# Fewer and wider rope passes, rounding on VectorE, and the context values placed by DMA one block earlier

### Which function is being tuned?

```python
x = x + xattn0(layernorm(x), ctx, mask)              # softmax over 64 context tokens, one head
x = x + mxfp4_ffn(layernorm(x))                      # weights rounded to FP4 in blocks of 32, GELU
x = x + xattn1(layernorm(x), ctx)                    # 16 query heads, 4 key/value heads, head size 128
x = x + int5_ffn(layernorm(x))                       # weights in blocks of 64, best of 16 scales
# x is 8 x 256 x 256, ctx is 8 x 64 x 256, float32
def xattn1(x, h):
    q, k, v = rms_norm(x @ wq) * q_w, rms_norm(x @ wk) * k_w, x @ wv
    k_ctx, v_ctx = rms_norm(h @ wk_ctx) * k_w, h @ wv_ctx
    q = q * cos + rotate_half(q) * sin               # rotate_half: concat(-x2, x1)
    k = k * cos + rotate_half(k) * sin
    p = softmax(q @ concat(k_ctx, k).T / sqrt(128) + causal)
    return (p @ concat(v_ctx, v)) @ wo
# int5: per block base = max|w| / 15; of 16 shrunken scales the one of least error;
# w = clip(round(w / scale), -15, 15) * scale
```

### What does the change do?

The two tables for rope, `cosw` and `sinw`, become one table `ropew` whose sine half is stored with its halves swapped. VectorE multiplies q (and k) by both in one pass, and GpSimd, which adds the two products, reads the second with its halves swapped. `vc` becomes a buffer of the whole program; its memory serves the first block as the staging buffer of the weights, and SyncE fills it (zeros and context values) by DMA at the end of the first block. VectorE's two memsets at the opening of the second block go. The rounding of the int5 weights goes from GpSimd to VectorE; GpSimd's last normalisation adds the negated mean instead of subtracting the mean. Waits that other waits already imply are left out. The order of the calls on all engines is laid anew in the first block and around the loop's two ends (not shown; apart from the rounding, each engine has the same calls as before).

```diff
-        stage_f = local("stage_f", [P, 2, 2048], F32)
-        stage_o = stage_f[:].rearrange("p a n -> p (a n)").rearrange("p (k n) -> p k n", n=D)
+        vc = sb["vc"]
+        vc_mem = vc[:].rearrange("p t z b g d -> p (t z b g d)")
+        stage_f = vc_mem[:, 0:8192].bitcast(F32).rearrange("p (a n) -> p a n", a=2)
+        stage_o = stage_f.rearrange("p a n -> p (a n)").rearrange("p (k n) -> p k n", n=D)
         stage_q = stage_f
         stage_c = flat("xT_hi").rearrange("p (h i n) -> p h i n", h=DH, i=2)
         ctx_keys = flat("xT_lo")[0:T].rearrange("p (b d) -> p b d", b=NB)
-        wc_hi = local("wc_hi", [P, DH, NG, 2, HD], BF16)
-        wc_lo = local("wc_lo", [P, DH, NG, 2, HD], BF16)
+        wc_hi, wc_lo = (vc_mem[:, 8192 + i * 2048:10240 + i * 2048].rearrange("p (h g i d) -> p h g i d", h=DH, g=NG, i=2)
+                        for i in range(2))
+        ctx_hi, ctx_lo = (vc_mem[0:T, 12288 + i * 2048:14336 + i * 2048].rearrange("k (b d) -> k b d", b=NB)
...
+        zero = local("zero", [P, NG * HD // 2], BF16)
...
+            sp.wait_ge(piece_lo, len(PIECES))
+            sp.wait_ge(kv_act, len(UNITS))
+            sp.wait_ge(kv_dve, len(UNITS))
+            sp.wait_ge(read_out, NB)
+            sp.wait_ge(half_set, 2)
+            for half in range(2):
+                sp.dma_start(vc[(1 - half) * T:(2 - half) * T, half].rearrange("k z b (e g) d -> k (z b e) (g d)", e=2),
+                             zero[(1 - half) * T:(2 - half) * T].unsqueeze(1).to_broadcast([T, 4 * NB, NG * HD // 2])
+                             ).then_inc(sb["vc_set"], 16)
+                for z, src in enumerate((vf_hi, vf_lo)):
+                    for odd in range(2):
+                        sp.dma_start(vc[half * T:(half + 1) * T, half, z].rearrange("k (r b) g d -> k b r (g d)", b=2)[:, odd],
+                                     src[odd * T:(odd + 1) * T].rearrange("k r g d -> k r (g d)")
+                                     ).then_inc(sb["vc_ready"], 16)
...
@@ table(i)
-                nc.gpsimd.tensor_tensor(sb["cosw"][:, i], sb["rope"][:, 0], nrm, ALU.mult)
-                swapped = sb["norms"][:, i].rearrange("p (a h d) -> p a h d", a=1, h=2)[:, :, ::-1, :]
+                nc.gpsimd.tensor_tensor(sb["ropew"][:, 0, i], sb["rope"][:, 0], nrm, ALU.mult)
+                swapped = sb["rope"][:, 1].rearrange("p t (h d) -> p t h d", h=2)[:, :, ::-1, :]
                 for t in range(TT):
-                    last = nc.gpsimd.tensor_tensor(sb["sinw"][:, i, t].rearrange("p (h d) -> p h d", h=2),
-                                                   sb["rope"][:, 1, t].rearrange("p (h d) -> p h d", h=2),
-                                                   swapped[:, 0], ALU.mult)
+                    last = nc.gpsimd.tensor_tensor(sb["ropew"][:, 1, i, t].rearrange("p (h d) -> p h d", h=2),
+                                                   swapped[:, t], sb["norms"][:, i].rearrange("p (h d) -> p h d", h=2),
+                                                   ALU.mult)
                 last.then_inc(table_set, 1)
...
@@ project_q, project_kv
-                part(pe, q_squared, m)
                 part(pe, q_roped, m)
...
-                part(pe, kv_act, m)
                 part(pe, kv_dve, m)
...
@@ score(p, i)
-                pe.wait_ge(xq_lo, unit_at(g, b, 1) + 1)
-                for t in range(TT):
-                    pe.wait_ge(k_moved[t], 16 * (NG * b + g + 1))
+                if h % REP == 0:
+                    pe.wait_ge(xq_lo, unit_at(g, b, 1) + 1)
+                    for t in range(TT):
+                        pe.wait_ge(k_moved[t], 16 * (NG * b + g + 1))
...
@@ ScalarE: square_k, turn_q, values
-                part(act, q_scaled, m - 1)
...
-                part(act, scored, head(B - 1, 2 * g + 2, 0))
...
-                part(act, wo_done, NP * b + j - 1)
...
@@ GpSimd: rotate_q, turned_k
-                nc.gpsimd.tensor_tensor(rot[:, t, 0:REP], rc[:, 0:REP], rs[:, 0:REP], ALU.add
+                nc.gpsimd.tensor_tensor(halves(rot[:, t, 0:REP]), halves(roped[:, 0, 0:REP]),
+                                        halves(roped[:, 1, 0:REP])[:, :, ::-1, :], ALU.add
...
-                nc.gpsimd.tensor_tensor(rot[:, t, REP], rc[:, REP], rs[:, REP], ALU.add).then_inc(k_turned, 1)
+                nc.gpsimd.tensor_tensor(halves(rot[:, t, REP:]), halves(roped[:, 0, REP:]),
+                                        halves(roped[:, 1, REP:])[:, :, ::-1, :], ALU.add).then_inc(k_turned, 1)
...
@@ GpSimd: deviation, normed, deq_round
+                nc.gpsimd.tensor_scalar(nmean[:], mv[:, :, 0], -1.0, 1.0, ALU.mult, ALU.mult)
...
-                    last = nc.gpsimd.tensor_scalar(xn[:, t, :], X[:, GT * i + t, :], mv[:, t, 0:1], rstd[:, t:t + 1],
-                                                   ALU.subtract, ALU.mult)
+                    last = nc.gpsimd.tensor_scalar(xn[:, t, :], X[:, GT * i + t, :], nmean[:, t:t + 1], rstd[:, t:t + 1],
+                                                   ALU.add, ALU.mult)
                 last.then_inc(norm_done, 1)
-
-            def deq_round(q):
-                pool.wait_ge(deq_in, q + 1)
-                part(pool, deq_done, q - 1)
-                nc.gpsimd.tensor_scalar(tick[:, q % 2], unit[:, q % 2], MAGIC, MAGIC - QMAX, ALU.add, ALU.max
-                                        ).then_inc(deq_near, 1)
-                pool.wait_ge(deq_near, 2 * q + 1)
-                nc.gpsimd.tensor_scalar(whole[:, q % 2], tick[:, q % 2], MAGIC + QMAX, -MAGIC, ALU.min, ALU.add
-                                        ).then_inc(deq_near, 1)
 
...
@@ VectorE: rope, and the opening of its loop
-                cosw = sb["cosw"][:, kv, t].unsqueeze(1).to_broadcast([P, heads, HD])
-                nc.vector.tensor_tensor(rc[:, to], src, cosw, ALU.mult)
-
-                swapped = src.rearrange("p r (h d) -> p r h d", h=2)[:, :, ::-1, :]
-                sinw = sb["sinw"][:, kv, t].rearrange("p (a h d) -> p a h d", a=1, h=2
-                                                      ).to_broadcast([P, heads, 2, HD // 2])
-                return nc.vector.tensor_tensor(rs[:, to].rearrange("p r (h d) -> p r h d", h=2), swapped, sinw,
+
+                w = sb["ropew"][:, :, kv, t].unsqueeze(2).to_broadcast([P, 2, heads, HD])
+                return nc.vector.tensor_tensor(roped[:, :, to], src.unsqueeze(1).to_broadcast([P, 2, heads, HD]), w,
                                                ALU.mult)
...
-            nc.vector.memset(vc[T:P, 0], 0.0).then_inc(vc_set, 1)
...
-            nc.vector.memset(vc[0:T, 1], 0.0).then_inc(vc_set, 1)
...
@@ VectorE, after the loop, and GpSimd's calls
+            deq_round(0)
+            deq_round(1)
...
@@ SyncE, second block
-            for half in range(2):
-                for z, src in enumerate(("vf_hi", "vf_lo")):
-                    for odd in range(2):
-                        sp.dma_start(vc[half * T:(half + 1) * T, half, z].rearrange("k (r b) g d -> k b r (g d)", b=2)[:, odd],
-                                     sb[src][odd * T:(odd + 1) * T].rearrange("k r g d -> k r (g d)")
-                                     ).then_inc(vc_ready, 16)
-
```

More of the change, by code:

```diff
@@ L603, in _ @@
+            up(4, 3)
             down(4, 1)
+            turn(1, 6)
+            ctx_kv(4)
             up(5, 0)
+            down(4, 2)
             up(5, 1)
-            down(4, 2)
             down(4, 3)
[L608 to L611, removed]
             piece_rest(12)
             piece_rest(13)
+            up(5, 2)
+            down(5, 0)
+            turn_kt(4)
+            piece_rest(14)
+            up(5, 3)
+            down(5, 1)
@@ L970, in _ @@
-            gelu_high(5, 2)
-            gelu(5, 3)
-            turn(1, 6)
-            gelu_high(5, 3)
-            find_square(30)
-            find_square(31)
-            find_round(33)
+            find_round(33)
+            piece_low(14)
+            kt_high(4)
+            gelu_high(6, 0)
+            gelu(6, 1)
+            piece_low(15)
+            find_square(30)
+            find_round(34)
+            gelu_high(6, 1)
+            piece_low(16)
+            ctx_squares(5)
+            gelu(6, 2)
@@ L1554, in _ @@
-            find_total(26)
-            gelu_low(5, 1)
             find_distance(29)
+            gelu_low(5, 3)
+            stat(2, 1)
+            stat(2, 2)
             find_total(27)
+            kt_low(4)
+            find_distance(30)
+            stat(2, 3)
+            gelu_low(6, 0)
             find_total(28)
-            find_distance(30)
+            gelu_low(6, 1)
             find_distance(31)
+            ctx_rest(5)
+            ffn_add(5)
+            stat(2, 4)
             find_total(29)
-            attn_add(7)
+            find_total(30)
@@ L1824, in unit_of, with halves @@
             return n // 2 % NG, n // NP, n % 2
+        def halves(z):
+            return z.rearrange("p r (h d) -> p r h d", h=2)
         def unit_at(g, B, t):
@@ L2117, in _ @@
             down(1, 5)
```

(189 more changed lines are left out.)

1381 lines of the change are left out of this document (584 added, 797 removed).

### What did one profiled run look like?

The page is one execution under the profiler, slowest core; times in us unless marked ns, Lnnn a source line. Parts: engine busy times, 40 slices in busy tenths (PEclk is TensorE's granted clock), DMA queues, the critical chain, the costliest instruction groups (busy, mean ns, idle before and its releaser), DMA issues. The chain is left out here.

```text
span 886.9 us, 19482 instructions
## 1 busy us (share of the span) xinstructions
PE 723.6 (82%) x5915; PEld 519.3 (59%) x5980; DVE 776.1 (88%) x1794; ACT 715.0 (81%) x2233; POOL 496.6 (56%) x887
## 2 busy tenths in 40 slices
PE   2774796688627799999999999999997977767997
PEld 2333574455314577777777777777775756443765
DVE  4799889888898999999999999999998998645654
ACT  2562799999957999999999999999998966633442
POOL 5632550265438666666666666666657578987300
PEclk9685896899758999999999999999999999988999
DMA  9412000002041454454445445444453344500001
GB/s 252 161 48 95 1 1 1 1 6 91 0 86 19 72 82 82 81 84 86 78 89 84 82 86 78 90 78 87 82 77 75 67 84 107 96 1 1 24 25 48
DMA packets 171559, 59.68 MB, mean 67 GB/s; under 512 B 155584, under 2 KB 169152, under 8 KB 171200
## 3 DMA queue, kind: packets, MB, share of 16 engines
q1 hardware_dynamic: 168528, 55.68, 31.8%
q10 hardware_dynamic: 2928, 2.75, 1.1%
HBM read 16.46 MB, written 2.10 MB: 21 GB/s over the span
## 5 line engine op out<-in xcount | busy, mean ns | idle before, releaser
L2188 ACT ACTIVATE c_p_s<-c_p_s,c_nbias,c_qrms 128x192 f32<-128x192 f32 (+1 forms) x256 | 207.5, 1077 | 7.8 <-POOL c_nbias L2511 7.8
L2201 ACT ACTIVATE c_parts<-c_p_s,c_rinv 128x192 bf16<-128x192 f32 (+1 forms) x256 | 160.3, 1007 | 5.7 <-DVE c_rinv L2728 5.6
L2188 ACT ACTIVATION_READ_ACCUMULATOR c_p_s<-c_p_s,c_nbias,c_qrms 128x1 f32 x256 | 162.4, 742 | 0.0
L112 ACT ACTIVATE off<-off,back 128x512 f32<-128x512 f32 x128 | 128.8, 1033 | 5.1 <-DVE off L105 5.0
L98 ACT ACTIVATE near<-mag,fifteen 128x512 uint8<-128x512 f32 x128 | 127.8, 1023 | 2.2 <-PEq L137 2.2
L2160 ACT ACTIVATE c_junk<-c_p_q 128x128 bf16<-128x128 f32 x256 | 103.0, 837 | 10.6 <-PE c_p_q L1838 10.6
L2737 DVE SCALAR_TENSOR_TENSOR c_parts<-c_p_s,c_rinv,c_parts 128x192 bf16<-128x192 f32 (+1 forms) x256 | 111.2, 479 | 0.1
L2511 POOL TENSOR_TENSOR c_nbias<-c_smax,c_qrms 128x2 f32<-128x2 f32 x128 | 27.9, 218 | 129.2 <-DVE c_smax L2719 128.9
L1887 PE MATMUL c_p_s<-c_kT,c_qT_hi 128*128 128x128 bf16 (+1 forms) x512 | 99.4, 246 | 0.0
L2160 ACT ACTIVATION_READ_ACCUMULATOR c_junk<-c_p_q 128x1 f32 x256 | 96.9, 765 | 0.0
L2719 DVE TENSOR_REDUCE c_smax<-c_p_s 128x1 f32<-128x192 f32 (+1 forms) x256 | 95.9, 418 | 0.5 <-PE c_p_s L1887 0.5
(11 more groups left out here) (260 smaller groups left out, 2765.3 us busy)
## 6 DMA issues: line engine op xcount, KB each, us to landing
X<-in_x ACTq DMA_DIRECT2D x4, 512.0 KB, 11.4
a_stage_f<-in_wq SPq DMA_DIRECT2D x1, 2048.0 KB, 7.6
a_stage_f<-in_wo SPq DMA_DIRECT2D x1, 2048.0 KB, 8.2
c_pT<-c_parts SPq DMA_TRANSPOSE x128, 3.3
out<-X SPq DMA_DIRECT2D x8, 256.0 KB, 2.5
a_stage_f<-in_up SPq DMA_DIRECT2D x2, 512.0 KB, 8.8
a_stage_f<-in_down SPq DMA_DIRECT2D x2, 512.0 KB, 12.8
mag<-in_w_fc SPq DMA_DIRECT2D x1, 1024.0 KB, 15.2
```

The source lines that it names most:

```text
L112: self.nc.scalar.activation(self.off(n), self.off(n), ACT.Square, bias=self.sb["back"][:, x:x + 1], scale=float(SHRINKS[x])).then_inc(self ...
L2188: last = nc.scalar.activation(s, s, ACT.Exp, bias=nbias[:, n % 4, t:t + 1], scale=qrms[:, 2 * j + i, t:t + 1], accum_out=rsum[:, n % 4, t: ...
L2201: last = nc.scalar.activation(parts[:, j % 2, i, at], p_s[n % 3][:, at], ACT.Copy, scale=rinv[:, n % 4, t:t + 1])
```

### What were the times without the change?

| what | value |
|---|---|
| median of 3 runs | 892.83 us (891.16 to 894.59) |
| profiled execution, its own time | 888.71 us |
| its span | 886.9 us |
| VectorE (DVE) busy | 776.1 us, 88% |
| TensorE (PE) busy | 723.6 us, 82% |
| ScalarE (ACT) busy | 715.0 us, 81% |
| GpSimd (POOL) busy | 496.6 us, 56% |
| chain that ended last | POOL 9%, PE 7%, DVE 4%, issue 3%, ACT 2% of the span |
| GpSimd's second rounding pass (L2536), 700 to 840 us | 8 passes, 15.4 us |
| GpSimd's scaling of k (L2488), 128x128, in the loop | 375 ns a pass |
| TensorE busy, 740 to 790, 790 to 840 and 840 to 887 us | 34.02, 39.98 and 42.23 us |

### Did it help?

The edit saved 3.9% of the run time.

The changed kernel takes 857.64 us (median of 4 runs, 856.09 to 858.80) against 892.0 us for the kernel before on the same chip: ratio 0.9612, 95% interval 0.9582 to 0.9642, or 34.4 us less. The forecast was 867 us.

The account below looks back on a forecast made before the run. The prediction took VectorE to set the pace in the attention loop and GpSimd after it. From 892.8 us it took 5 (opening), 7 (loop) and 14 (tail) to reach 867 us, range 851 to 883.

Parts of the forecast that it names:

- the stretch behind the loop: Tail: GpSimd loses 16 rounding passes, 32 us; the chain passes to TensorE, with 31 us of gaps; 14 us counted.
- the loop: Long attention loop: one pass over both products saves about 0.11 us a step, 7 us over 64 steps, if ScalarE can follow.
- several us either way: Whole kernel: the new order of calls may move the 867 us sum by this much.
- so of its 31 us of gaps not all can close: Tail: TensorE is busy for 116 of the last 147 us, so 14 us were counted as gain.
- no more than 0.6 us a pass: Tail: VectorE takes the 16 rounding passes at this cost, 10 us, into time in which it waited.
- The normalising passes: Tail: 16 passes of 1.38 us may halve, 10 us, if subtract is the cause of their cost per element.
- it might hide slack: Loop, 500 to 600 us: ScalarE also shows busy throughout, but its records overlap so much that they may hide slack.
- The opening: Opening of the second block: VectorE loses two memsets of 3.47 us each; 5 us of the 7 us counted.
- The worry that the DMAs at the end of the first block hold it up: End of first block: waits for the moved copies and zeros may hold it a little, so 5 of 7 us counted.

### Why was the prediction right, and which steps of it missed?

The main cause of the gain is that the rounding of the int5 weights left GpSimd, which paced the stretch behind the loop. Before, the chain of that stretch ran through GpSimd, which rounded the int5 weights in 16 passes of about 2 us while VectorE waited 23.8 us for them. The change gives the rounding to VectorE, where 16 passes take 7.8 us. With the rounding alone put back on GpSimd, the changed kernel took 882.7 us for 857.6, 25.1 us more, and VectorE's wait came back with 22.7 us. From the first pass over the weights to the end the kernel before took 150.4 us, the changed one 126.1 us, and the changed one with the rounding back 150.9 us. The rounding was not moved alone in the kernel before.

- *The range and the direction held.* The forecast was 867 us (851 to 883) and the kernel took 857.6 us. That the sum came within 10 us is in part luck: the stretch behind the loop was counted too low and the loop too high, and an earlier end of the first block was counted only as "several us either way".

- *The stretch behind the loop was counted at 14 us and gave 24.3 us,* or 20.2 us if it is counted from the 51st of the 64 steps of the loop, since the new order may have moved some work ahead of the first pass over the weights. The step that failed took TensorE's busy time for fixed: of the last 147 us TensorE was busy for 116, "so of its 31 us of gaps not all can close", and 14 us were counted, about half. TensorE's busy time was not a fixed floor: it fell from 119.7 to 113.9 us, by 5.8 us, with nearly the same number of matmuls (851 and 845, the six fewer are worth under 1 us by an estimate of 0.14 us each), while the mean granted clock rose from 0.95 to 0.98 of 2.4 GHz. The gaps fell from 30.8 to 12.3 us, 18.5 us. The two make 24.3 us. That the rounding would move at no more than 0.6 us a pass was right (0.42 and 0.55 us).

- *The normalising passes do get cheaper with add in place of subtract.* The forecast was a halving, 10 us for 16 of them; they fell from 21.9 to 12.2 us together, and a group of four from 4.9 to 2.2 us where nothing else held it up. With the old form alone put back the kernel took 864.6 us, 7.0 us more. This was a guess from the cost per element next to another scalar pass, and it held.

- *The loop was counted at 7 us and gave nothing.* The step that failed is that VectorE sets the pace there because it is busy in all 100 us from 500 to 600 us. ScalarE was busy in all of them too; the forecast named it, but thought that it might hide slack, and it was the one that set the pace. A 128x128 squaring pass that takes 0.28 us on an idle ScalarE took 1.10 us in the loop before and after, and the mean step took 7.30 us before and after. With the rope pass split in two again the changed kernel took 857.0 us, the same time. With ScalarE's squares cut to 16 of 128 elements, which leaves out most of each sum, it took 844.9 us; with that and the rope split, 854.6 us. So the wide pass does save VectorE 0.12 us a step, worth 9.7 us once ScalarE is lighter, and nothing while ScalarE sets the pace. The limits lie close together: with two rope passes and light squares the mean step was 7.27 us, hardly under ScalarE's 7.30 us. The Trainium skill, "Perfetto Trace Analysis", section "Optimizing Scalar/DVE Operations", says that a VectorE instruction carries a data-access overhead, about 125 ns on PSUM, and that grouping can improve throughput if the engine is saturated. Here the grouping saved 0.06 us for q (2 x 0.60 against 1.14), less than that figure, and an engine that was busy all the time was not enough for the saving to show.

- *The opening was counted at 5 us, and its memsets are worth 4.8 us:* with them put back the kernel took 862.5 us. The worry that the DMAs at the end of the first block hold it up did not come true. SyncE had issued the last one by 248.4 us, while VectorE was at the search passes that fill that stretch until 249.3 us.

- *Not counted as a term: the first block ended earlier,* by 5.9 us in the two profiles. The same first block, in five kernels with edits elsewhere, ended up to 2.8 us later than in the changed kernel, so 3 to 6 us is what the profiles support. The new order of calls, with what else differs there, was not run apart, so which part of it brings this stays open. So does why the way from the 51st step of the loop to the first pass over the weights grew from 67.7 to 71.8 us.

The single edits, put back, cost 25.1, 7.0, 4.8 and 0 us, together 36.9 us, more than the whole gain of 34.4 us, although the earlier end of the first block is in none of them. They overlap, and the rounding's 25.1 us is measured in an order of calls that was laid for the other place: with it back, TensorE's granted clock was 0.78 between 730 and 790 us, where the kernel before had about 0.94, and the way from the 51st step to the end took 223.0 us, where the kernel before took 218.1 us.

### What carries over to other kernels?

When two engines both show 100%, compare the duration of one pass with the same pass on an idle engine. Here ScalarE's passes stretched from 0.28 to 1.10 us; it set the pace, and a saving on VectorE was worth nothing until ScalarE got lighter. The sign worked in one direction only. VectorE's wide rope pass took 1.23 us at the opening and 1.22 us in the loop, but it took no longer, 1.20 us, in the kernel with ScalarE's squares cut, where VectorE set the pace (busy in 100.0 of 100 us, and a second rope pass cost 9.7 us there). So a pass that does not stretch proves no room; take work off the other engine and see.

Behind a saturated loop, look for the engine that others wait for, and move its dearest passes to the one that waits. Gaps of TensorE understated here what a relieved chain gives back, since the clock granted rose from 0.95 to 0.98 as the gaps closed.

### What did the runs show that was not expected?

- GpSimd's cost hangs on the form of the pass, not only on the elements. Over 256 elements (subtract, mult) takes 1.21 us a pass and (add, mult) 0.54 us (4.85 and 2.18 us for four), though the mean is also read from another tile. The two rounding passes over 512, (add, max) and (min, add), take 1.93 us at the least, against 1.27 us for an addition of two tensors.
- VectorE's and GpSimd's passes held each other up while GpSimd did the rounding. VectorE's passes that scale the rounded weights, with two operands in SBUF, had a median of 0.693 us before, but two of the eight took 1.75 us; in the changed kernel all eight took 0.681 to 0.694 us. Both long ones began 0.07 us after a GpSimd pass over two tensors and ended about 0.55 us after it. The other way round, a rounding pass of GpSimd that began 0.05 us after one of these VectorE passes took 2.44 us for 1.93. From the kernel before:

```profile
L3064 DVE TENSOR_TENSOR mag<-mag,near x8: 692/693/1750, 741.3 to 805.3; 128x512 f32<-128x512 f32 x8
```

```profile
738.39 0.67 DVE L3049 TENSOR_TENSOR mag<-xT_hi,near 128x512 f32<-128x512 f32 x1
...
741.28 0.69 DVE L3064 TENSOR_TENSOR mag<-mag,near 128x512 f32<-128x512 f32 x1 [2.22 <-POOL mag L2536]
...
745.81 1.75 DVE L3064 TENSOR_TENSOR mag<-mag,near 128x512 f32<-128x512 f32 x1 [0.33 <-POOL mag L2536]
```

```profile
737.28 1.95 POOL L2533 TENSOR_SCALAR mag<-mag 128x512 f32<-128x512 f32 x1
...
741.33 2.44 POOL L2533 TENSOR_SCALAR mag<-mag 128x512 f32<-128x512 f32 x1
743.85 1.93 POOL L2536 TENSOR_SCALAR mag<-mag 128x512 f32<-128x512 f32 x1
745.74 1.27 POOL L2541 TENSOR_TENSOR off<-mag,xT_hi 128x512 f32<-128x512 f32 x1
```

And from the changed kernel:

```profile
L2823 DVE TENSOR_TENSOR mag<-mag,near x8: 681/688/694, 730.9 to 769.7; 128x512 f32<-128x512 f32 x8
```

The Trainium skill, "SBUF — State Buffer", section "SBUF: two separate sides", has VectorE's passes with two SBUF inputs and GpSimd's passes that read SBUF share a port pair as an exclusive lock, held for the whole instruction by the one that starts first. The times of the passes held up agree with that, and one does not: a VectorE pass with two SBUF inputs that began at 738.39 us, within GpSimd's rounding pass of 737.28 to 739.23 us, took 0.67 us. No run here isolates the lock.
